# Contiguous 512 KB input blocks, and an earlier read of a flag, in an eight-core FFN kernel with a low-rank correction

**Trace summary.** One profiled execution on the slowest core, in us unless ns is written; L12 is line 12 of the kernel. 1 busy time (PEld: TensorE's weight loads), 2 busy tenths in 40 slices (PEclk: granted clock), 3 DMA queues, 4 the chain that ended last, 5 costly groups with the idle time before them and its releaser, 6 DMA issues.

```text
span 243.9 us, 2559 instructions; the slowest of 8 cores (237.4 to 243.9 us)
## 1 busy us (share of the span) xinstructions
PE 219.4 (90%) x990; PEld 171.0 (70%) x990; DVE 143.1 (59%) x204; ACT 107.6 (44%) x100; POOL 25.3 (10%) x19
## 2 busy tenths in 40 slices
PE   0095889999799999999999999999999997699995
PEld 0073668878588788788787777887887874487543
DVE  0001937298869328869879897524252635197683
ACT  2355657687751388845614753003141100095620
POOL 0000000012144033224000000000010010014000
PEclk9999999999999999999999999999999999689999
DMA  6999971917799918356155000000002030069965
GB/s 95 269 303 333 290 249 40 294 50 199 218 299 302 319 45 212 134 172 165 24 158 137 35 0 0 3 0 0 0 3 86 1 87 15 3 197 247 212 202 180
DMA packets 10672, 34.01 MB, mean 139 GB/s; under 512 B 1568, under 2 KB 2080, under 8 KB 10656
## 3 DMA queue, kind: packets, MB, share of 16 engines
q1 hardware_dynamic: 9792, 30.59, 42.7%
q0 software_dynamic: 864, 3.21, 6.0%
HBM read 31.70 MB, written 2.10 MB: 139 GB/s over the span
## 4 chain that ended last, share of the span: by engine, by line
PE 74%; DMA 9%; SPq 6%; DVE 4%; issue 4%; ACT 2%; DVEq 0%
PE h_ps L425 41%; PE h_ps L502 10%; DMA b_land<-in_B 7%; PE h_ps L438 6%; PE side L418 4%; PE h_ps L634 3%; SPq L304 3%; DMA cand_x<-in_x_rows,cand_row 2%; PE h_ps L573 2%; SPq L300 1%; DVE tok_max L838 1%; PE side L395 1%; PE h_ps L436 1%; PE h_ps L435 1%; PE side L416 1%
## 5 line engine op out<-in xcount | busy, mean ns | idle before, releaser
L425 PE MATMUL h_ps<-w_hi,x_hi 128*128 128x512 f32 x496 | 123.3, 399 | 13.2 <-ACT w_hi L683 13.2
L425 PEld LDWEIGHTS h_ps<-w_hi,x_hi 128*128 128x128 f32 x496 | 94.6, 191 | 33.4 <-issue 13.6
L838 DVE TENSOR_REDUCE tok_max<-h_ps 128x1 f32<-128x1024 f32 x27 | 32.8, 1221 | 25.4 <-PE h_ps L438 25.3
L665 ACT ACTIVATE x_hi<-x_land_even 128x1024 fp32r<-128x1024 f32 x16 | 16.7, 1058 | 22.5 <-DMA x_land_even<-in_x_t 19.7
L672 ACT ACTIVATE sq<-x_land_odd 128x2048 bf16<-128x2048 f32 x8 | 15.2, 1906 | 17.2 <-DVE sq_sum L844 17.1
L361 POOL TENSOR_TENSOR w_sq_sum<-w_sq_sum,w_sq 128x1152 bf16<-128x1152 bf16 x7 | 18.0, 2578 | 41.6 <-ACT w_sq L678 41.6
L502 PE MATMUL h_ps<-w_hi,x_lo 128*128 128x512 f32 x64 | 18.5, 425 | 3.6 <-issue 3.6
L438 PE MATMUL h_ps<-b_hi,xa_hi 128*128 128x512 f32 x62 | 19.2, 393 | 2.3 <-DVE xa_hi L818 1.4
L672 ACT ACTIVATE sq<-x_land_even 128x2048 bf16<-128x2048 f32 x8 | 15.2, 1906 | 12.7 <-DVE sq_sum L844 12.7
L418 PE MATMUL side<-x_hi,a_hi 128*128 128x512 f32 x64 | 17.3, 395 | 2.5 <-ACT a_hi L695 2.5
L665 ACT ACTIVATE x_hi<-x_land_odd 128x1024 fp32r<-128x1024 f32 x16 | 16.5, 1054 | 3.5 <-DMA x_land_odd<-in_x_t 3.5
(11 more groups left out here) (143 smaller groups left out, 216.6 us busy)
## 6 DMA issues: line engine op xcount, KB each, us to landing
x_land_even<-in_x_t SPq DMA_DIRECT2D x16, 512.0 KB, 6.8
x_land_odd<-in_x_t SPq DMA_DIRECT2D x16, 512.0 KB, 5.7
w_land<-in_W SPq DMA_DIRECT2D x8, 512.0 KB, 13.9
weight_f<-in_weight SPq DMA_DIRECT2D x8, 512.0 KB, 10.0
res<-in_bias SPq DMA_DIRECT2D x4, 512.0 KB, 7.6
res<-in_x_rows POOLq DMA_DIRECT2D x4, 512.0 KB, 8.3
out<-res SPq DMA_DIRECT2D x7, 256.0 KB, 2.9
a_land<-in_A SPq DMA_DIRECT2D x1, 512.0 KB, 13.7
```

The source lines that it names most:

```text
L425: nc.tensor.matmul(ps[:, hs], x_hi[:, c % 2, k, tok(j)], w_hi[:, k, hs], start=k == 0, stop=False)
L665: nc.scalar.activation(x_hi[:, c % 2, 2 * p:2 * p + 2, :], x_land[c % 2][:, 2 * p:2 * p + 2, :], ACT.Copy).then_inc(x_hi_ready, 1)
L838: nc.vector.tensor_reduce(tok_max[:, n:n + 1], h, AX.X, ALU.max, apply_absolute_value=True).then_inc(screened, 1)
```

**Timings so far.**

| | before |
|---|---|
| timed, median of 3 (lowest to highest) | 265.44 us (249.13 to 267.21) |
| the profiled execution's own time | 245.83 us |
| its span, slowest core (all cores) | 243.9 us (237.4 to 243.9) |
| TensorE busy | 219.4 us, 90% |
| VectorE, ScalarE busy | 143.1 us, 107.6 us |
| moved by DMA | 34.01 MB, mean 139 GB/s |
| landing of a 512 KB load of x (even, odd chunks), of W, of weight | 6.8, 5.7, 13.9, 10.0 us |

**Task.**

```python
H   = einsum('btd,od->bto', x, W)                  # x (32, 128, 1024), W (1024, 1024), all f32
xa  = einsum('btd,brd->btr', x, A[idx])            # A (8, 16, 1024), one of 8 adapters per sequence
h   = H + einsum('btr,bor->bto', xa, Bm[idx]) * scalings[idx]
amax_x, amax_w = max(abs(h)), max(abs(weight))     # over the whole tensors
x_scale = amax_x / 358.4
w_scale = max(amax_x, amax_w) / 358.4
out = x + einsum('bsd,od->bso', fp8(h / x_scale) * x_scale, fp8(weight / w_scale) * w_scale) + bias
```

**Patch.** The host lays x, W and the FFN weight out in DRAM so that each piece of 512 KB that one load brings is contiguous; the piece of one partition is 4 KB, as before. TensorE reads the flag at pair 33 instead of pair 37 of `corr`. That place is now ahead of the turn of the exact value, which stays at pair 36; the spread stays at pair 39. The wait for `every_col_ready` is new, and lies in the part that is jumped over where the flag is 0.

```diff
-MASK_AT, SCREEN_AT, EXACT_XA_AT, SECOND_AT, VALUE_AT, PATH_AT, SPREAD_AT, FIRST_Q_AT, LAST_AT = (
-    10, 19, 20, 23, 36, 37, 39, 54, PER_CHUNK * TILES_PER_SEQ)
+MASK_AT, SCREEN_AT, EXACT_XA_AT, SECOND_AT, PATH_AT, VALUE_AT, SPREAD_AT, FIRST_Q_AT, LAST_AT = (
+    10, 19, 20, 23, 33, 36, 39, 54, PER_CHUNK * TILES_PER_SEQ)
...
                 sp.dma_start(x_land[c % 2][:, 2 * p:2 * p + 2, :],
-                             x_t[c, :, 2 * p:2 * p + 2, :]).then_inc(x_landed[c % 2][p], 16)
+                             x_t[c, p, :, :, :]).then_inc(x_landed[c % 2][p], 16)
...
-                sp.dma_start(w_land[:, k, :], W[:, k, :]).then_inc(w_landed[k], 16)
+                sp.dma_start(w_land[:, k, :], W[k, :, :]).then_inc(w_landed[k], 16)
...
-                        sp.dma_start(weight_f[:, k, :], weight[:, k, :]).then_inc(weight_landed[k], 16)
+                        sp.dma_start(weight_f[:, k, :], weight[k, :, :]).then_inc(weight_landed[k], 16)
...
             turn_column(cand_top8[:, 1:2], side[0:1, HALF:HALF + P], cand_second_turned)
-            corr(SECOND_AT, VALUE_AT)
-            pe.wait_ge(cand_value_ready, 1)
-            turn_column(cand_value[:, 0:1], side[0:1, HALF + P:HALF + 2 * P], cand_value_turned)
-            corr(VALUE_AT, PATH_AT)
+            corr(SECOND_AT, PATH_AT)
             pe.wait_ge(flag_ready, 1)
             many = pe.value_load(flag[0:1, 0:1], min_val=0, max_val=1)
             with pe.If(many == 1):
...
                 turn_column(all_col[:, 0:1], side[0:1, HALF:HALF + P], every_col_turned)
-
-            corr(PATH_AT, SPREAD_AT)
+                pe.wait_ge(every_col_ready, 2)
+
+            corr(PATH_AT, VALUE_AT)
+            pe.wait_ge(cand_value_ready, 1)
+            turn_column(cand_value[:, 0:1], side[0:1, HALF + P:HALF + 2 * P], cand_value_turned)
+            corr(VALUE_AT, SPREAD_AT)
             pe.wait_ge(amax_ready, 1)
             nc.tensor.matmul(side[:, HALF + 2 * P:HALF + 2 * P + 2], ones[0:1, :], amax_row[0:1, :],
...
-    turned = laid_out(rows.reshape(CHUNKS, N, KT, P), 0, 3, 2, 1)
+    turned = laid_out(rows.reshape(CHUNKS, N, PAIRS, 2, P), 0, 2, 4, 3, 1)
...
-        "W": laid_out(f(L0_cond_W).reshape(D, KT, P), 2, 1, 0),
+        "W": laid_out(f(L0_cond_W).reshape(D, KT, P), 1, 2, 0),
...
-        "weight": laid_out(f(L0_ffn_weight).reshape(D, KT, P), 2, 1, 0),
+        "weight": laid_out(f(L0_ffn_weight).reshape(D, KT, P), 1, 2, 0),
```

**Estimate beforehand.** Loads bound the kernel until 35 us, then TensorE, busy 141.4 of 142.8 us. Contiguous blocks gain 1.1 us, the flag 0 us: 1 us less in sum, 248 us predicted, range 243 to 267.

**Effect.** The kernel now needs 3.7% more time.

| | before | with the change |
|---|---|---|
| timed, median of 4 (all) | 257.28 us (248.12, 249.13, 265.44, 267.21) | 257.99 us (257.63 to 258.15) |
| ratio of the compared executions | | 1.0373, 95% interval 1.0271 to 1.0474 |
| the profiled execution's own time | 245.83 us | 257.63 us |
| its span, slowest core (all cores) | 243.9 us (237.4 to 243.9) | 255.6 us (253.6 to 255.6) |
| mean granted TensorE clock of its cores | 0.979 to 0.993 | 0.868 to 0.881 |

What follows compares the result with a forecast made beforehand.

Steps and rivals of the forecast that it cites:

- That spread, not the change, sets the range: Whole kernel: timed executions of 249.1 to 267.2 us, against 245.8 us profiled, set the predicted range of 243 to 267 us.
- strongest way to slower: Loads gain nothing; gap and slow stretch grow or slack is overrun on another core: 6 us, 255 us; slower's chance 0.07.
- Both move ahead of the value's turn; neither goes: At the flag's branch: TensorE's 3.6 us idle and the next 6.0 us at half clock only move earlier; 0 us.
- the scales come 1.7 us later: After the spread: scales and first quantised rows at 220.1 instead of 218.4 us; the 2.1 us of slack hold the delay.
- TensorE's own work sets the end: Kernel's tail: TensorE's work up to 225.7 us sets the end either way, so the flag's move gives 0 us.
- I count half, 1.1 us: Start's loads, 22.8 us from 12.2 us on: 333 instead of 300 GB/s would save 2.3 us; half is counted.

**Why the prediction missed.**

The prediction gave 248 us (243 to 267) and about 1 us less than before; the measured median, 257.99 us, lies in that range, but the measured ratio says 3.7% slower and the forecast was faster by less than half a per cent. Two steps failed: the one on the spread of the executions, which decides the measured outcome, and the one on the flag, which decides what the change is worth at equal clock.

**The main cause of the measured outcome** is TensorE's granted clock. In the profile of the changed kernel it is 0.81 on all eight cores from about 31 to 190 us; sixteen products take 4.20 us there instead of 3.63, and the stretch from the start of chunk 1 to the end of the core's own chunk is 19.8 us longer. In the four executions behind the result, 24 cores at a mean clock of 0.868 to 0.881 took 253.6 to 256.2 us, and the 8 cores at 0.985 to 1.000, in the same executions, took 233.2 to 236.7 us. Run again twice, on two chips, the same kernel took medians of 240.6 us, ratios of 0.9776 (0.9735 to 0.9817) and 0.9787 (0.9735 to 0.9839) to the kernel before it. The change makes this kernel 2.1 to 2.2% faster where both kernels have a granted clock near 1.00; the 1.0373 sets its low level against executions of the old kernel at 248 and 249 us, while the two later executions of the old kernel that had cores at 0.87 took 261.9 us.

The Trainium skill has a rule for such a level: "TensorE: Matmul & The Clock Gate", section "Seeing it yourself", says that a peak-current limiter takes a die to 13/16 of the clock, 0.8125, once three of its cores run dense matmuls, and holds it while the load lasts. The 0.81 of the trace agrees with its level. Two of its parts do not fit these runs: the low level came to two cores of a die while the other two stayed at 0.96 and above, and with all eight cores dense it stayed away in 10 of the 12 later executions of the change. What trips it here stays open. With zeros in most of x it did not come in six executions, which is no proof beside five of six with real data on the same chip; and a tie to the denser start was not separated from chance, as later executions had low cores in 5 of 30 with contiguous blocks and in 2 of 34 with the old layout. Why all four executions behind the result had them is open too.

**"That spread, not the change, sets the range": the step that failed for the outcome.** The prediction saw executions from 249 to 267 us and treated them as noise around one time. In later executions of the old kernel the times fall into two groups, 243 to 249 us and, with two cores at 0.87, 261.9 us. Which level an execution gets is worth some 19 us (255 against 236 us for cores of one execution), more than any term of the sum. So the ratio could come out slower by the draw of the levels alone, and the prediction gave slower a chance of 0.07 for other reasons. Its strongest way to slower was an overrun of slack, at 6 us and 255 us: near the time, with the wrong cause. The slack, the time from the first quantised rows to TensorE's taking them up, was not overrun: it is 0.4 us on all eight cores with the change. It was 0.4 to 2.1 us before, and the longer values stand where the 30 products ahead of it ran in part at half clock.

**"Both move ahead of the value's turn; neither goes": the step that failed for the kernel's worth.** The prediction moved the 3.6 us of idle TensorE at the flag, and 6 us at half clock behind it, as a fixed block, and gave them 0 us. These sizes are those of one core; on the eight cores the gap was 2.0 to 3.6 us, and the half clock came on six of them, on five of these for about 3.4 us. With the flag's move alone the gap is 0.4 to 0.9 us on the eight cores, the granted clock stays at 1.00 from 200 to 220 us, and the kernel takes 0.9843 (0.9817 to 0.9870) of the time before, 4.0 us less by the medians. What is fixed is the time from the last wait that holds TensorE's sequencer to the first product behind the jump: 4.3 to 5.3 us on every core that was read. Before, that wait was the one for the exact value, ready at 204.43 us on the slowest core; only the turn of that value (two small products that bring a column into one row) and one pair of products were queued behind it, and the next product came at 209.31. The flag itself had been ready since 199.25. After the change the last wait is the flag's, and most of ten pairs is still to be worked off when it is there. With the turn of the second values, from which the flag is made, six pairs later, four pairs ahead of the read, the gap was back at 3.1 to 3.6 us, the half clock behind it too, and the kernel 4.6 us slower than the full change. The price of a jump can be read under the Trainium skill's "Runtime: NRT & Kernel Launch", section "Instruction fetch mechanics": a taken branch to a target outside the window that is held forces a fetch of that part before execution can go on. The jump here passes the code of 32 sequences, so the rule fits the gap, but no run split the 4.8 us between loading the flag and fetching code.

The forecast that the scales come 1.7 us later fell with that step. They come earlier: in the profile with the flag's move alone the spread of the maximum follows 9.0 to 9.5 us behind the second values' turn on the eight cores, against 10.6 to 11.2 us on seven cores before and 13.1 us on the slowest (198.24 to 211.32). That TensorE's own work sets the end was right; the prediction took that work as ending at the same time all the same, with the gap and the half clock in it.

**"I count half, 1.1 us" for contiguous blocks** had the sign right and the place wrong. It let the rate rise in the 22.8 us from 12.2 us on, above 300 GB/s. With contiguous blocks alone the four cores that had been late moved 301 to 330 GB/s from 12 to 28 us, and 312 to 320 in the kernel before. The rate rose in the first 12 us, where the prediction had counted nothing: in the kernel before, four cores moved 173 to 180 GB/s there and four 218 to 235, and with contiguous blocks all move 209 to 239. From these rates 1.1 to 2.1 us of loading are saved on the late cores, as an estimate; B is rounded 3.2 to 5.0 us earlier on them, and what makes the rest was not taken apart. In the time, contiguous blocks alone measure 0.9903 (0.9868 to 0.9937), 2.4 us, twice the term. Of the 3 to 5 us on the late cores part is lost on the way: in the two profiles the last core ends its own chunk at 180.3 us before and at 178.2 us with contiguous blocks alone. One place is near 62 us, where TensorE waits for the scaled low-rank factor from VectorE: 1.2 to 3.2 us on the eight cores before, 1.6 to 3.9 us with contiguous blocks alone, and the 3.85 us stand on the core that ends last, with a granted clock of 0.77 from 55 to 70 us. In the full change it is 1.2 to 3.5 us in one profile and 1.2 to 4.1 us in the other, so the wait differs from core to core and from execution to execution, and that it eats the gain is not shown.

**What to carry to other kernels.**

Before a comparison of all-core kernels is explained, set the granted clock of each core beside its span: at 0.87 and at 0.99 the same code took about 255 and 236 us in one execution. Ahead of a jump that TensorE takes, count the products queued between the last wait that TensorE must pass and the read of the flag: in this kernel 4.3 to 5.3 us passed from that wait to the first product behind the jump, queued work hid its part of them, and a wait placed in between threw that away. Follow a gain at the start through the next wait on another engine, on every core, before it is counted in the time: 3 to 5 us on four cores became 2.4 us of the kernel.

**What the runs showed of the hardware.**

In the 11 executions with cores at a mean clock of 0.861 to 0.883, these were always whole pairs, 0 and 1, 2 and 3, 4 and 5, or 6 and 7, and never one core alone. In the profiled execution all eight cores went to 0.81 between 29 and 32 us and left it between 190 and 192 us, while TensorE of the slowest core was busy for 14.00 of the 14 us from 180 to 194 us.

Pieces of 4 KB at strides of 16 and 32 KB in DRAM slowed the transfers of the first 12 us on four cores only (173 to 180 GB/s against 209 to 239 from contiguous blocks). The third load of W took 1.5 to 2.2 us to issue on these cores, 0.8 to 1.8 us on the other four, and 0.4 to 0.6 us on all eight from contiguous blocks, while its median landing, 13.9 us before and 14.3 us with the change, hardly differs.

Behind a gap of 2.0 to 3.6 us at the flag the granted clock fell to 0.50 on six of eight cores of the kernel before, and on all eight with gaps of 2.4 to 3.6 us in the two other kernels that have them; with gaps of 0.2 to 1.1 us it stayed at 1.00.
